# Differential attention in a ViT layer: the two maps' scores as 64-row matmuls, one bank for background pieces, an earlier output take

## The diff under test

Each head's queries lose their zero padding: q4 has one copy of 128 rows, and each map's scores are a matmul over its own 64 rows, into its own bank (0 and 1 for even slots, 2 and 3 for odd). Both are issued before the two causal masks are added. Background pieces, which used banks 1, 3, 6, 6 in the four slots of a head, all use bank 6. VectorE takes a head's output at the head of a slot and not behind the row maxima, the combination and the copy. The scratch is laid out so that two stores write a group's split (four before) and one load brings a head's queries (two before), and four of the first image's eight split stores are issued inside the loop.

```diff
-        q4 = sb("q4", [P, QB, 2, S], F32R)
+        q4 = sb("q4", [P, QB, S], F32R)
...
-        PIECE_BANK = (1, 3, BG, BG)
+        PIECE_BANK = (BG, BG, BG, BG)
...
         def score_view(i):
-            nk, k = P * (i + 1), 2 * (i % 2)
-            if 2 * nk <= 512:
-                return ps[:, k, :].rearrange("p (m n) -> p m n", m=2)[:, :, 0:nk]
-            return ps[:, k:k + 2, 0:nk]
+            k = 2 * (i % 2)
+            return ps[:, k:k + 2, 0:P * (i + 1)]
...
-                for c in range(4):
-                    part = c // 2 if qk == 0 else c % 2
-                    sp.dma_start(head_dram[b % 2, qk, g, :, :, c, :, :].rearrange("j m d n -> (j m) d n"),
-                                 (qs, ks)[qk][:, part, g, 0:S].bitcast(F32)).then_inc(split_out[min(g, 1)], 16)
+                split = head_dram[b % 2, qk, g].rearrange("j m d c n -> (j m d) c n")
+                for part in range(2):
+                    cols = slice(2 * part, 2 * part + 2) if qk == 0 else slice(part, 4, 2)
+                    sp.dma_start(split[:, cols, :],
+                                 (qs, ks)[qk][:, part, g, 0:S].bitcast(F32).unsqueeze(1).to_broadcast([P, 2, S])
+                                 ).then_inc(split_out[min(g, 1)], 16)
...
-                for m in range(2):
-                    sp.dma_start(q4[4 * HS * m:4 * HS * (m + 1), n % QB, m, :].bitcast(F32),
-                                 head_dram[b % 2, 0, g, j, m].rearrange("c d n -> (c d) n")
-                                 ).then_inc(head_in[n % QB], 16)
+                sp.dma_start(q4[:, n % QB, :].bitcast(F32),
+                             head_dram[b % 2, 0, g, j].rearrange("m d c n -> (m d c) n")).then_inc(head_in[n % QB], 16)
...
-            for j in range(2 * NG):
+            for j in range(2):
                 split_store(0, j)
-                splits[j > 1] += 1
-                if j == 1:
-                    for n in range(QB):
-                        head_load(n)
+                splits[0] += 1
+            for n in range(QB):
+                head_load(n)
+            for j in range(2, 4):
+                split_store(0, j)
+                splits[1] += 1
...
+                if sl in (1, 2, 5, 6):
+                    split_store(0, 4 + (1, 2, 5, 6).index(sl))
+                    splits[1] += 1
...
             for sl in range(END):
+                c = sl - L_Y
+                if 0 <= c < B * SLOTS and c % NQ == NQ - 1:
+                    take_y(c // NQ)
                 if sl < B * SLOTS:
                     n, i = divmod(sl, NQ)
                     dve.wait_ge(s_ps, sl + 1)
...
-                c = sl - L_Y
-                if 0 <= c < B * SLOTS and c % NQ == NQ - 1:
-                    take_y(c // NQ)
                 if sl in piece_at:
                     piece(*piece_at[sl], PIECE_BANK[sl % NQ])
...
-                bank_free({2: 1, 3: 3}.get(i))
+                bank_free(2 * (i % 2) + 1)
                 dst = score_view(i)
                 for m in range(2):
-                    nc.tensor.matmul(dst[:, m, :], q4[:, n % QB, m, P * i:P * (i + 1)], k4[:, n % QB, 0:nk],
+                    rows = slice(4 * HS * m, 4 * HS * (m + 1))
+                    nc.tensor.matmul(dst[:, m, :], q4[rows, n % QB, P * i:P * (i + 1)], k4[rows, n % QB, 0:nk],
                                      start=True, stop=False)
+                for m in range(2):
                     last = nc.tensor.matmul(dst[:, m, P * i:nk], identb[:, :], causal[:, :], start=False, stop=True)
                 last.then_inc(s_ps, 1)
```

More of the change, by code:

```diff
@@ L70, in vit_layer @@
     ys = nc.dram_tensor("y_rows", [YR, D], F32, kind="Internal").ap()
-    head_dram = nc.dram_tensor("head_scratch", [2, 2, NG, HG, 2, 4, HS, S], F32, kind="Internal").ap()
+    head_dram = nc.dram_tensor("head_scratch", [2, 2, NG, HG, 2, HS, 4, S], F32, kind="Internal").ap()
     with ExitStack() as ctx:
@@ L317, in split_store @@
                     for k in range(QB):
-                        sp.wait_ge(head_in[k], 48 * len([n for n in range(H * (b - 1)) if n % QB == k]))
-                for c in range(4):
-                    part = c // 2 if qk == 0 else c % 2
-                    sp.dma_start(head_dram[b % 2, qk, g, :, :, c, :, :].rearrange("j m d n -> (j m) d n"),
-                                 (qs, ks)[qk][:, part, g, 0:S].bitcast(F32)).then_inc(split_out[min(g, 1)], 16)
+                        sp.wait_ge(head_in[k], 32 * len([n for n in range(H * (b - 1)) if n % QB == k]))
+                split = head_dram[b % 2, qk, g].rearrange("j m d c n -> (j m d) c n")
[4 more added lines that the diff above has]
+                                 ).then_inc(split_out[min(g, 1)], 16)
             def head_load(n):
                 b, g, j = n // H, n % H // HG, n % HG
-                sp.wait_ge(split_out[min(g, 1)], 128 * (b + 1) if g == 0 else 64 * splits[1])
+                sp.wait_ge(split_out[min(g, 1)], 64 * (b + 1) if g == 0 else 32 * splits[1])
                 wait(sp, s_ps, NQ * (n - QB + 1))
-                for m in range(2):
-                    sp.dma_start(q4[4 * HS * m:4 * HS * (m + 1), n % QB, m, :].bitcast(F32),
-                                 head_dram[b % 2, 0, g, j, m].rearrange("c d n -> (c d) n")
-                                 ).then_inc(head_in[n % QB], 16)
+                sp.dma_start(q4[:, n % QB, :].bitcast(F32),
+                             head_dram[b % 2, 0, g, j].rearrange("m d c n -> (m d c) n")).then_inc(head_in[n % QB], 16)
                 sp.dma_start(k4[:, n % QB, :].bitcast(F32),
-                             head_dram[b % 2, 1, g, j].rearrange("m c d n -> (m c d) n")).then_inc(head_in[n % QB], 16)
+                             head_dram[b % 2, 1, g, j].rearrange("m d c n -> (m d c) n")).then_inc(head_in[n % QB], 16)
             sp.wait_ge(x_ps, DC)
@@ L458, in piece @@
                     act.wait_ge(qk_ps, t * (2 * NG) + (i + 1))
-                    wait(act, split_out[min(g, 1)], t * (128 if g == 0 else 128 * (NG - 1)))
+                    wait(act, split_out[min(g, 1)], t * (64 if g == 0 else 64 * (NG - 1)))
                     wait(act, ts_ps, 2 * t)
@@ L542, in _ @@
             nc.vector.memset(blk[:, :, :], 0.0).then_inc(setup, 1)
-            nc.vector.memset(q4[:, :, :, :].bitcast(F32), 0.0).then_inc(dve_const, 1)
+            nc.vector.memset(q4[:, :, :].bitcast(F32), 0.0).then_inc(dve_const, 1)
             nc.vector.memset(qblk[:, :, :].bitcast(F32), 0.0).then_inc(setup, 1)
@@ L941, in scores @@
                 if i == 0:
-                    pe.wait_ge(head_in[n % QB], 48 * (n // QB + 1))
-                bank_free({2: 1, 3: 3}.get(i))
+                    pe.wait_ge(head_in[n % QB], 32 * (n // QB + 1))
+                bank_free(2 * (i % 2) + 1)
                 dst = score_view(i)
                 for m in range(2):
-                    nc.tensor.matmul(dst[:, m, :], q4[:, n % QB, m, P * i:P * (i + 1)], k4[:, n % QB, 0:nk],
+                    rows = slice(4 * HS * m, 4 * HS * (m + 1))
+                    nc.tensor.matmul(dst[:, m, :], q4[rows, n % QB, P * i:P * (i + 1)], k4[rows, n % QB, 0:nk],
                                      start=True, stop=False)
+                for m in range(2):
                     last = nc.tensor.matmul(dst[:, m, P * i:nk], identb[:, :], causal[:, :], start=False, stop=True)
```

## The computation

```python
q1 = (x @ Wq1).reshape(Bx, Tx, H, hs)          # H = 16, hs = 16; the same for q2, k1, k2
v = (x @ Wv).reshape(Bx, Tx, H, 2 * hs)
att1 = jnp.einsum('bqhd,bkhd->bhqk', q1, k1) * scale
att2 = jnp.einsum('bqhd,bkhd->bhqk', q2, k2) * scale
...                                            # causal mask, then
a1 = jax.nn.softmax(att1, axis=-1)
a2 = jax.nn.softmax(att2, axis=-1)
att = a1 - lam_full[None, :, None, None] * a2
y = jnp.einsum('bhqk,bkhd->bqhd', att, v)
```

## Where the time went without the edit

| what | value |
|---|---|
| median of 3 runs | 1538.07 us |
| profiled execution: its time, its span | 1532.54 us, 1531.0 us |
| TensorE matmuls, busy over the span | 1194.0 us (78%), granted clock 0.795 |
| VectorE, ScalarE, GpSimd busy | 882.6, 689.8, 422.7 us |
| 300 to 500 us: PE, DVE, ACT busy; granted clock | 185.28, 134.58, 97.75 us; 0.87 |
| 500 to 700 us: the same | 186.32, 132.27, 99.10 us; 0.87 |
| 840 to 900 us: the same | 54.06, 38.47, 27.42 us; 0.50 |
| 900 to 1531 us (experts): the same | 394.39, 330.80, 284.92 us; 0.79 |

### Its profile

One profiled execution on the slowest core, in us unless ns is written; L12 is line 12 of the kernel. 1 busy time (PEld: TensorE's weight loads), 2 busy tenths in 40 slices (PEclk: granted clock), 3 DMA queues, 4 the chain that ended last, 5 costly groups with the idle time before them and its releaser, 6 DMA issues. The chain is left out here.

```text
span 1531.0 us, 22549 instructions
## 1 busy us (share of the span) xinstructions
PE 1194.0 (78%) x6152; PEld 925.8 (60%) x6152; DVE 882.6 (58%) x2471; ACT 689.8 (45%) x2007; POOL 422.7 (28%) x436
## 2 busy tenths in 40 slices
PE   6885989899998999998999984754252599977881
PEld 5564755687666777657776773532132477766760
DVE  3343676666766567765666652888701244456667
ACT  2153445445454454454454431333132377756660
POOL 0000120110111011200111011177775366655551
PEclk9896689699778699795676556587676799999896
DMA  9156325643345524265111104722224755666545
GB/s 220 59 193 207 99 86 171 220 140 103 96 145 169 157 70 134 68 186 193 42 56 42 42 1 144 236 104 106 106 109 159 225 165 177 184 214 213 176 144 197
DMA packets 158828, 212.76 MB, mean 139 GB/s; under 512 B 33658, under 2 KB 113153, under 8 KB 156686
## 3 DMA queue, kind: packets, MB, share of 16 engines
q1 hardware_dynamic: 140810, 174.87, 37.3%
q0 software_dynamic: 15616, 34.72, 6.2%
q10 hardware_dynamic: 2312, 2.10, 0.4%
HBM read 110.34 MB, written 109.62 MB: 144 GB/s over the span
## 5 line engine op out<-in xcount | busy, mean ns | idle before, releaser
L528 ACT ACTIVATE pr<-ps,negm 128x128 f32<-128x128 f32 (+3 forms) x512 | 265.2, 524 | 384.5 <-DVE negm L751 384.3
L751 DVE TENSOR_REDUCE negm<-ps 128x2 f32<-128x256 f32 (+3 forms) x256 | 210.4, 822 | 203.0 <-PE ps L950 202.1
L975 PEld LDWEIGHTS ps<-v,att_t 128*128 128x128 f32 x1280 | 215.3, 244 | 72.8 <-issue 71.7
L975 PE MATMUL ps<-v,att_t 128*128 128x32 f32 x1280 | 215.3, 307 | 53.2 <-DVE yraw L689 53.2
L948 PE MATMUL ps<-k,q 128*128 128x128 f32 (+3 forms) x512 | 216.2, 480 | 18.9 <-DMA k<-head_scratch 15.1
L1249 POOL DMA_INDIRECT y_rows<-x2t x192 | 189.8, 989 | 142.7 <-ACT x2t L1323 73.2
L413 POOL TENSOR_TENSOR ysq<-y 128x512 f32<-128x512 f32 (+1 forms) x20 | 20.8, 1039 | 706.5 <-DVE y L707 706.5
L1242 POOL DMA_INDIRECT x_pages<-wres,slot x136 | 132.1, 971 | 66.2 <-issue 36.5
L1314 ACT COPY hsh<-wres 128x512 f32 x192 | 118.8, 619 | 61.5 <-issue 55.0
L960 PE MATMUL ps<-ident,pr 128*128 128x128 f32 x640 | 144.0, 333 | 0.0
L1730 PE MATMUL ps<-hsh,hid 128*128 128x256 f32 x384 | 130.0, 422 | 16.5 <-DVE hid L1576 12.4
(11 more groups left out here) (265 smaller groups left out, 1803.9 us busy)
## 6 DMA issues: line engine op xcount, KB each, us to landing
x_pages<-empty_row SPq DMA_DIRECT2D x48, 544.0 KB, 4.6
x2t<-x_pages SPq DMA_DIRECT2D x192, 128.5 KB
head_scratch<-qs SPq DMA_DIRECT2D x64, 256.0 KB
head_scratch<-ks SPq DMA_DIRECT2D x64, 256.0 KB
q<-head_scratch SPq DMA_DIRECT2D x128, 128.0 KB, 2.9
k<-head_scratch SPq DMA_DIRECT2D x64, 256.0 KB, 3.3
xraw<-in_x_dram SPq DMA_DIRECT2D x4, 2048.0 KB, 11.1
wres<-in_L_ffn_up_w_dram SPq DMA_DIRECT2D x8, 1024.0 KB, 12.2
```

The source lines that it names most:

```text
L528: e = nc.scalar.activation(pr[:, n % 2, m, po[i]:po[i] + nk], score_view(i)[:, m, :], ACT.Exp, bias=negm[:, n % 2, i, m:m + 1], accum_out= ...
L751: nc.vector.tensor_reduce(negm[:, n % 2, i, :], score_view(i), AX_X, ALU.max, negate=True).then_inc(max_sb, 1)
L975: last = nc.tensor.matmul(ps[:, YB, VD * i:VD * (i + 1)], att_t[:, po[i] + P * j:po[i] + P * (j + 1)], v[:, b % 2, j, VD * n:VD * (n + 1)] ...
```

## A guess before measuring

The prediction took TensorE as the limit from about 120 to 900 us. Its terms, 53 + 35 - 30 + 4 = 62 us off 1538, gave about 1476 us, range 1430 to 1522.

## Timing with the edit

Change in run time: -2.9%.

The kernel after took 1490.76 us (median of 4 runs, 1489.94 to 1496.32) against 1537.31 us of the kernel before on the same chip: a ratio of 0.971, 95% interval 0.967 to 0.975, so about 45 us less. The profiled execution spans 1488.2 us where it spanned 1531.0.

What follows compares the result with a forecast made beforehand.

Steps and rivals of the forecast that it cites:

- The output take: Values matmuls waiting on VectorE: taking the output ahead of the row maximum removes that wait, about 53 us off TensorE's path.
- The two half-height matmuls side by side: Each slot's two score matmuls, on different row halves and banks, overlap: about 50 us, counted at two thirds, 35 us.
- All pieces through one bank: Background pieces wait until the piece before is read out: about 200 slots at 0.15 us average, 30 us back.
- The stores: Fewer store issues before the first head save some of the 15.1 us first scores wait for their load, say 4.
- The way it could have ended slower: Halves do not overlap and some 200 pieces each wait 0.5 us: 47 us more, 1585 us; chance of slower 0.08.

## Review

### Why the prediction was right on the total and wrong in two of its parts

The forecast was 1476 us with a range of 1430 to 1522; 1490.8 us lies inside it. The main cause of the gain is the early output take: alone it brings the kernel from 1532 to 1472 us (ratio 0.960), and with the new scratch layout and its stores to 1433 us (0.931). The rest of the change gives back more than half of that: the 64-row halves 38 us, and the single piece bank, together with separate banks for the two maps' scores and the masks behind both, 20 us. The total came out near the forecast by luck: gains that were forecast too small and a gain that was no gain at all offset each other.

- **The output take, forecast at 53 us.** Right in mechanism, too small in size. The wait of TensorE until VectorE had taken a head's output was 53.2 us over the attention, and after the change 1.2 us. Alone the edit brought 62 us. But that is not idle time gone: the idle time hardly moved (80.9 to 78.3 us, since head loads now came late), while the same matmuls were busy 53 us less, as the granted clock of the attention rose from 0.79 to 0.85. On top of the new stores the same edit took 26 us of idle and 56 us of busy time out of the attention (clock 0.80 to 0.87). The prediction priced a wait at its own length and held the clock fixed. Why the edit lifts the clock was not isolated; that it does was seen in both pairs of kernels.

- **The two half-height matmuls side by side, forecast to save 35 us (50 in full).** This step failed, with the sign. With padded queries, loaded in two parts, and all else as after, the kernel took 1452.4 us against 1490.8. The halves do run side by side: two of 512 columns take 0.44 us together and one alone 0.43. But the timeline it was worked out from shows only 128-row neighbours, and every change between 128-row and 64-row work costs 0.10 to 0.12 us, twice in a slot. At full clock and 512 columns 0.11 us saved stands against 0.10 us paid on the way in; at 128 and 256 columns a slot grew by 0.10 and 0.08 us, and at 384 by 0.03. The Trainium skill, TensorEngine Tiling (Array Packing), section Key Properties, has the rule that a change of tiling mode drains the engine; the traces agree that such a change costs time. Over 64 heads at full clock that would be about 12 us more, by addition. It explains why the pairs save nothing; it is not what the 38 us are made of.

- **Those 38 us are clock.** With the halves the granted clock of the attention is 0.79, with padding 0.87, and TensorE is busy 57 us longer, in matmuls that the edit doesn't touch too (305 against 284 ns for the values product), while it idles less (44.3 against 62.4 us). The 142 of 255 slots that ran at full clock in both kernels took 1.6 us less with the halves: there the cost of the changes of height was taken up by waits that got shorter. The whole difference lies in slots in which the clocks of the two kernels differed or changed. Behind the same wait of 1.7 us the clock fell to half in both kernels; it was back after 10.2 us with padding and after 20.5 us with the halves, with TensorE busy for 20.0 of the 20.5. With the masks put between the halves, four changes of height in a slot, TensorE idled 11.5 us in an attention of 908.2 and the clock there was the lowest of all, 0.74; the kernel took 1628.8 us. So idle time isn't what holds the clock down there. What it is in the half-height work that goes with the lower clock was not isolated: the halves and their changes of height always came together.

- **All pieces through one bank, forecast at 30 us back.** Right in direction; that the size is near is partly luck. On the kernel before it cost 38 us, but the waits that the prediction counted are only part of that: 14 us more idle, and 19 us more busy at a clock of 0.78. On top of the early take and the stores it cost 20 us (1432.7 to 1452.4), where the separate score banks and the later masks are in it too.

- **The stores, forecast at 4 us.** Right in direction, too small: 13 us alone, since the 15.1 us wait for the fourth head's load vanished whole. With the early take they are worth more, 0.960 to 0.931, about 44 us: the faster pipeline had made that kernel wait 37.3 us for loads.

- **The way it could have ended slower** supposed halves that don't overlap and a wait of 0.5 us for each piece. Neither came: the halves overlap, and with the single bank alone the idle time grew by 14 us over some 200 pieces. But the two costs did. By addition, halves and single bank without the early take and the stores would have lost; that kernel was not run.

### What to carry to other kernels

Price row-tiled matmuls with the way in and the way out: where the neighbours were full-height, as here, a pair of halves in a slot paid two changes of height and could save at most one of the two streams, and at full clock the pairs of 128 to 384 columns lost. Removing a wait can bring more than its length, and an edit with less idle time can still be slower: compare the busy time of untouched matmuls between two traces, and the slots that run at the same clock in both, before you book a gain as idle time. Bundle edits only after each was timed alone; here the edit that looked most like the point of the change cost 38 us, hidden behind the move of three lines that brought 62.

### What the runs showed of the hardware

At full clock a change between 128-row and 64-row matmuls cost about 0.12 us each way in single steps (0.43 against 0.31 us out, 0.16 against 0.04 us in), and 0.10 us in the way into a pair (0.46 against 0.36). The granted clock of a stretch of some 700 to 850 us, a mean of its two levels, 1.2 and 2.4 GHz, lay between 0.78 and 0.87 for nearly the same set of matmuls, and it did not follow idle time: 0.79 with 44.3 us idle (the kernel after), 0.79 with 80.9 us (before), 0.85 with 78.3 us (the early take alone), 0.87 with 62.4 us (padded), and 0.74 over 908 us with 11.5 us idle (masks between the halves). No wait of TensorE in the attention of the kernel after was longer than 2.5 us, and yet its mean of 0.79 says that some two fifths of it ran at the lower level.
